# A chain of four conditional residual layers: the order of the first block's weight and x preparation

## The chip, the cores and the metric

One core of a Trainium2 chip. The metric is the device time of one execution of the whole program, in microseconds, as the median of several runs. Engines are named PE (TensorE), ACT (ScalarE), DVE (VectorE), POOL (GpSimd) and SP (SyncE, which here only issues DMAs).

## The reference

x is (2, 2048, 512), float32. Four layers are added to it in turn; the change touches only the beginning of the first:

```python
ctx    = causal_ema(x, tau_ctx)
wg     = sigmoid(concat([x, ctx]) @ Wg.T + bg)      # Wg: (512, 1024)
gated  = x * wg
h1     = gelu(x @ Wn1.T + bn1)                      # Wn1: (128, 512)
mod    = 0.5 + sigmoid(h1 @ Wn2.T + bn2)
traces = [causal_ema(gated * mod[..., d], tau_raws[d]) for d in range(2)]
# temporal = blend of the traces; gate = sigmoid(temporal @ Wtemp.T + btemp)
# soma = gelu(x @ Wsoma.T + bsoma); out = layernorm((soma * gate) @ Wout.T)
```

The running average of x and the product with the context half of Wg can change places, since both are linear. So the kernel forms u = Wg[:, 512:] x, scans u over time, and adds v = Wg[:, :512] x.

## The kernel before, in words

**Tiling.** 4096 tokens are cut into 8 blocks of 512. x is held turned: 4 chunks of 128 features on the partitions by 512 tokens. A product of a 512 x 512 weight is four chunks of 128 output features, each one PSUM bank of 128 x 512, made of four input chunks.

**Precision.** Each operand is split into a high part (rounded to the fp32r format by ACT) and a low part (the rest, made by DVE), and each product is three matmuls: high by high, high by low, low by high (`product`, lines 605 to 612). One output chunk is thus 12 matmuls. So before a weight can be used it is loaded, turned by PE in 128 x 128 pieces (`turn`, L616, four pieces to a bank), read by ACT (L1010, `w_hi`), then by DVE (L1341, `w_lo`). `prepare` on PE, ACT and DVE does this for one chunk, with the banks pm0 to pm3 in rotation.

**Order.** Every engine has its own program in order, written out by hand; semaphores tie them together. Nothing is planned at run time. PE's program for block 0 (lines 761 to 782): turn the four x tiles of 128 tokens into banks pt0 and pt1 in rotation (`turn_x`, L643); turn Wn1 (`prepare(WN1)`); then `first_products`: the four high by high matmuls of h1 (L660), the 16 turns of the four chunks of the context weight (WGC), the other eight matmuls of h1 with the turn of the small vectors between them (L664, L666, L670), and u chunk 0 (lines 673 to 677). Then u chunks 1 to 3 with the turns of the x half of Wg (WGX) behind them:

```python
BEHIND_U = [[(WGX, [0])], [(WGX, [1, 2])], [(WGX, [3])], []]
```

The mod product stands behind u1 and its turns. After `ready(WGX)`, which waits for all low parts of WGX, come the v chunks with the turns of Wsoma and Wtemp behind them, the soma chunks, and from there the steady order of the blocks (`step`, lines 751 to 759). The last two layers follow in `step2`.

ACT reads each turned x tile twice: into x_h (high part, `x_high`) and into x_t (plain copy, `xcopy`), L1036 to L1041; then Wn1's high part stands between the two reads of the last tile (lines 1163 to 1168). Behind them come the four WGC high parts, the copy of the vectors, and gelu of h1. DVE makes the low part of each x tile from x_t and x_h in SBUF (L1348), then those of Wn1 and WGC, then that of h1, the constants, and the scans of u (L1363) with the low parts of WGX behind each.

**Loads.** SP issues all large loads of block 0 (lines 325 to 341): four x tiles, Wn1, WGC in one piece of 1 MB, eight small vectors, WGX, Wsoma, the transposing load of block 1's x (`turn_x(1)`, L284), Wtemp and so on. Wg is (512, 1024): a row tile is 128 output features by 512 inputs, 256 KB, of either half. The turned chunk k of a weight holds input features k for all outputs, so each chunk needs all four row tiles. POOL issues six small loads (biases, time constants, indices) once x tile 3 has landed (L487).

Of the kernel before, what the change touches and what calls it, by code (L numbers as in the profile page):

```python
# [5 lines left out]
P = 128  # L6
# [16 lines left out]
def residual_chain_kernel(nc: bass.Bass, t: dict, out: bass.AP):  # L23
# [23 lines left out]
    with ExitStack() as ctx:  # L47
# [3 lines left out]
        def sem(name):  # L51
            return ctx.enter_context(nc.semaphore(name))
# [74 lines left out]
        small_in, wide_in = sem("small_in"), sem("wide_in")  # L127
        weight_in = [sem(f"weight_in{n}") for n in range(6)]
        idx_in = sem("idx_in")

# [97 lines left out]

        BEHIND_U = [[(WGX, [0])], [(WGX, [1, 2])], [(WGX, [3])], []]
        BEHIND_V = [[(WSOMA, [0, 1])], [(WSOMA, [2, 3])], [(WTEMP, [0, 1])], [(WTEMP, [2, 3])]]  # L230

        def w_dest(n, k):
            if n == WN1:
                return (w[:, :, :].rearrange("p a b -> p (a b)") for w in (wn1_h, wn1_l))
            h, lo, at = [None, (wg_h, wg_l, NC), (wg_h, wg_l, 0), (ws_h, ws_l, 0), (wt_h, wt_l, 0),
                         (wo_h, wo_l, 0)][n]
# [30 lines left out]
        def _(sp):  # L267
            def load_weight(n):
                _, src, raw = L0W[n]
                if n == WTEMP:  # L270
                    sp.wait_ge(w_turned, W_BEFORE[WGC] + 4)
                if n == WOUT:
                    sp.wait_ge(w_turned, W_BEFORE[WTEMP] + 4)
                sp.dma_start(raw[:, :, :], src).then_inc(weight_in[n], 16)
# [43 lines left out]
            def store_n(j):  # L318
# [162 lines left out]
        def _(pool):  # L481
# [122 lines left out]
        def _(pe):  # L604
# [15 lines left out]
            def out_cols(m):  # L620
                return slice(m * P, (m + 1) * P)

            def prepare(n, chunks):
                pe.wait_ge(weight_in[n], 16)
                raw = L0W[n][2]
                for k in chunks:
                    c = W_BEFORE[n] + k
                    if c >= 4:
                        pe.wait_ge(w_hi, c - 3)
                        pe.wait_ge(w_lo, c - 3)  # L630
                    pieces = ([raw[:, 0, out_cols(q)] for q in range(4)] if n == WN1 else
                              [raw[:, q, out_cols(k)] for q in range(4)])
                    turn(pm[c % 4], pieces).then_inc(w_turned, 1)
# [9 lines left out]
            def turn_x(k):  # L643

                pe.wait_ge(x_in[k] if k < 2 else first_in[k - 2], 16)
                if k >= 2:
                    pe.wait_ge(xcopy, k - 1)
                turn(pt[k % 2], [x_first(k)[:, out_cols(c)] for c in range(NC)]).then_inc(tx_done, 1)

# [3 lines left out]
            def first_products():  # L653

                pairs = of_x(wn1_h, wn1_l, 0, slice(0, H))
                pe.wait_ge(x_high, TILES)
                pe.wait_ge(xcopy, TILES - 1)
                pe.wait_ge(w_hi, 1)
                for q, (ah, al, bh, bl) in enumerate(pairs):
                    nc.tensor.matmul(pt[0][:, :], ah, bh, start=(q == 0), stop=False)  # L660
                prepare(WGC, range(NC))
                pe.wait_ge(xlo, TILES)
                for ah, al, bh, bl in pairs:
                    nc.tensor.matmul(pt[0][:, :], ah, bl, start=False, stop=False)  # L664
                pe.wait_ge(small_in, 16 * len(vectors))
                nc.tensor.matmul(pc[0][:, 0:ROWS], h1[0:ROWS, 0:P], ident[0:ROWS, 0:ROWS],  # L666
                                 is_transpose=True).then_inc(rows_turned, 1)
                pe.wait_ge(w_lo, 1)
                for q, (ah, al, bh, bl) in enumerate(pairs):
                    last = nc.tensor.matmul(pt[0][:, :], al, bh, start=False, stop=(q == NC - 1))  # L670
                last.then_inc(h1_mm, 1)
                pe.wait_ge(xcopy, TILES)
                for q, pair in enumerate(of_x(wg_h, wg_l, NC, out_cols(0))):
                    pe.wait_ge(w_hi, W_BEFORE[WGC] + q + 1)
                    pe.wait_ge(w_lo, W_BEFORE[WGC] + q + 1)
                    last = product(u_bank[0][:, :], [pair], start=(q == 0), stop=(q == NC - 1))
                last.then_inc(u_mm, 1)

# [81 lines left out]

            pe.wait_ge(setup_done, 1)
            for k in range(TILES):
                turn_x(k)
            prepare(WN1, [0])
            first_products()
            for m in range(NC):
                if m == 1:
                    pe.wait_ge(rows_copied, 1)
                if m > 0:
                    u_chunk(0, m)  # L770
# [233 lines left out]
        def _(act):  # L1004
            def prepare(n, chunks):
                for k in chunks:
                    c = W_BEFORE[n] + k
                    hi, _ = w_dest(n, k)
                    act.wait_ge(w_turned, c + 1)
                    nc.scalar.activation(hi, pm[c % 4][:, :], ACT.Identity, scale=W_SCALE[n]).then_inc(w_hi, 1)  # L1010

# [23 lines left out]

            def first_x(k, dest, done):  # L1036

                tok = slice(k * P, (k + 1) * P)
                act.wait_ge(tx_done, k + 1)
                src = pt[k % 2][:, :].rearrange("p (c q) -> p c q", c=NC)  # L1040
                nc.scalar.activation(dest[:, :, tok], src, ACT.Identity).then_inc(done, 1)  # L1041

# [128 lines left out]
            nc.scalar.activation(col_all[:, :], pc[0][:, 0:ROWS], ACT.Identity).then_inc(rows_copied, 1)  # L1171
            act.wait_ge(rows_copied, 1)
# [159 lines left out]
        def _(dve):  # L1332
            def f32(ap):
                return ap.bitcast(F32)

            def prepare(n, chunks):
                for k in chunks:
                    c = W_BEFORE[n] + k
                    hi, lo = w_dest(n, k)
                    dve.wait_ge(w_hi, c + 1)  # L1340
                    nc.vector.scalar_tensor_tensor(lo, pm[c % 4][:, :], W_SCALE[n], f32(hi), ALU.mult,  # L1341
                                                   ALU.subtract).then_inc(w_lo, 1)
# [5 lines left out]
            def x_lo_part(k):  # L1348

                tok = slice(k * P, (k + 1) * P)  # L1350
                dve.wait_ge(xcopy, k + 1)
                nc.vector.tensor_tensor(x_l[:, :, tok], x_t[:, :, tok], f32(x_h[:, :, tok]),
                                        ALU.subtract).then_inc(xlo, 1)

# [429 lines left out]
```

## Time and profile before

| what | value |
|---|---|
| runs shown, median (lowest to highest of 3) | 757.39 us (757.36 to 757.73) |
| profiled execution, own time | 755.23 us |
| profiled execution, span | 753.3 us |
| PE busy | 743.6 us (99%), 3421 matmuls and turns |
| DVE busy | 534.3 us (71%) |
| ACT busy | 366.7 us (49%) |
| POOL busy | 113.4 us (15%) |

Times inside the profile count from the start of the span. A line of the page's slices gives PE nine tenths or more in all slices but the first and the last, which have seven. Matmuls overlap in the pipeline: one of 128 x 512 lasts about 0.4 us but the next starts about 0.23 us later, so PE's order of starts says more than its busy time. In a timeline, neighbours of one kind are merged (x4 stands for four instructions), and a bracket gives the idle time ahead and what ended it. SP's rows are the time that issuing a DMA takes, not the transfer; the DMA view gives the time from issue to landing.

### The profile page before, as it was taken

How to read it: one execution, taken by the hardware profiler on the slowest of the kernel's cores; microseconds unless marked ns; L12 is line 12 of the kernel's file. 1: busy time of each engine (PE TensorE's matmuls, PEld its weight loads, DVE VectorE, ACT ScalarE, POOL GpSimd, SP SyncE). 2: the span in 40 equal slices, each digit the busy share in tenths (PEclk: the TensorE clock that was granted, in tenths of full speed). 3: DMA queues.
4: the chain of work that ended last, by engine and by line, in shares of the span. 5: the costliest groups of instructions: out<-in, count | busy, mean ns of one | idle time of the engine just before them, and what ended most of it. 6: DMA issues, size and time to landing. Idle time of an engine off the chain costs nothing. (4 is left out here: it accounts for less than half of the span.)

```text
span 753.3 us, 10450 instructions
## 1 busy us (share of the span) xinstructions
PE 743.6 (99%) x3421; PEld 606.2 (80%) x3421; DVE 534.3 (71%) x786; ACT 366.7 (49%) x550; POOL 113.4 (15%) x222
## 2 busy tenths in 40 slices
PE   7999999999999999999999999999999999999997
PEld 6888888888888888888888788878888888888885
DVE  4598895695695595597587579866867767666645
ACT  5363346445535535535536543656564553636331
POOL 2000040031022013004004024114301021010110
PEclk9999999999999999999999999999999999999999
DMA  8964007916934953962971872526143131331002
GB/s 267 222 180 45 28 1 110 195 59 97 188 78 79 189 95 65 185 111 54 169 139 31 138 223 73 207 85 220 56 157 138 57 127 55 129 107 74 28 33 80
DMA packets 93020, 86.17 MB, mean 114 GB/s; under 512 B 61583, under 2 KB 75950, under 8 KB 90942
## 3 DMA queue, kind: packets, MB, share of 16 engines
q1 hardware_dynamic: 91614, 81.57, 45.2%
q10 hardware_dynamic: 1184, 4.23, 1.7%
q8 instruction: 15, 0.25, 0.1%
q0 software_dynamic: 192, 0.00, 0.1%
q14 instruction: 15, 0.12, 0.1%
HBM read 33.33 MB, written 25.20 MB: 78 GB/s over the span
## 5 line engine op out<-in xcount | busy, mean ns | idle before, releaser
L609 PE MATMUL pc<-x_h,wg_h 128*128 128x512 f32 x224 | 88.8, 396 | 0.0
L611 PE MATMUL pc<-x_h,wg_l 128*128 128x512 f32 x224 | 88.1, 393 | 0.0
L610 PE MATMUL pc<-x_l,wg_h 128*128 128x512 f32 x224 | 87.7, 391 | 0.0
L1421 DVE TENSOR_TENSOR_SCAN stage_b<-alpha,carry,stage_b 128x512 f32<-128x512 f32 x64 | 78.5, 1268 | 0.0
L1100 ACT ACTIVATE ctx_t<-ctx_t,col_all 128x512 f32<-128x512 f32 x32 | 23.1, 723 | 57.1 <-DVE ctx_t L1401 57.1
L609 PE MATMUL pm<-wo_h,s_h 128*128 128x512 f32 x128 | 50.7, 396 | 0.0
L611 PE MATMUL pm<-wo_h,s_l 128*128 128x512 f32 x128 | 50.6, 395 | 0.0
L610 PE MATMUL pm<-wo_l,s_h 128*128 128x512 f32 x128 | 50.6, 395 | 0.0
L726 PE MATMUL pm<-t_h,wt_l 128*128 128x512 f32 x128 | 50.6, 395 | 0.0
L724 PE MATMUL pm<-t_h,wt_h 128*128 128x512 f32 x128 | 50.5, 395 | 0.0
L725 PE MATMUL pm<-t_l,wt_h 128*128 128x512 f32 x128 | 50.3, 393 | 0.0
L609 PEld LDWEIGHTS pc<-x_h,wg_h 128*128 128x128 f32 x224 | 42.2, 188 | 9.8 <-issue 0.6
L611 PEld LDWEIGHTS pc<-x_h,wg_l 128*128 128x128 f32 x224 | 42.1, 188 | 9.4
L610 PEld LDWEIGHTS pc<-x_l,wg_h 128*128 128x128 f32 x224 | 42.1, 188 | 9.1
L503 POOL TENSOR_TENSOR newton<-mv,const 128x4 f32<-128x4 f32 x16 | 9.6, 600 | 251.5 <-DVE mv L1635 181.1
L1415 DVE SCALAR_TENSOR_TENSOR stage_b<-mod,w_blend,ctx_t 128x512 f32<-128x512 f32 x64 | 45.7, 756 | 2.4 <-DVE ctx_t L1405 1.5
L1374 DVE SCALAR_TENSOR_TENSOR gate<-gate,soma 128x512 f32<-128x512 f32 x32 | 21.9, 698 | 35.6 <-ACT gate L1055 35.6
L1106 ACT ACTIVATE t_h<-stage_b 128x512 fp32r<-128x512 f32 x32 | 20.4, 636 | 47.9 <-DVE stage_b L1428 47.7
L1055 ACT ACTIVATE gate<-pm,col_all 128x512 f32<-128x512 f32 x32 | 21.6, 688 | 45.2 <-PE pm L726 29.9
L1256 ACT ACTIVATE stage_a<-pm,nbias,rstd 128x512 f32<-128x512 f32 x16 | 11.6, 775 | 55.9 <-POOL nbias L519 55.8
L1601 DVE SCALAR_TENSOR_TENSOR s_l<-pc,seq_b,s_h 128x512 fp32r<-128x512 f32 x28 | 21.0, 750 | 24.0 <-ACT x_t L1231 24.0
L611 PE MATMUL pc<-x_h,ws_l 128*128 128x512 f32 x96 | 38.0, 396 | 0.0
(245 smaller groups left out, 1932.7 us busy)
## 6 DMA issues: line engine op xcount, KB each, us to landing
x_planes<-x_pairs SPq DMA_DIRECT2D x52, 256.0 KB, 7.4
xt_scratch<-x_t SPq DMA_DIRECT2D x8, 1024.0 KB, 10.3
n_scratch<-stage_a SPq DMA_DIRECT2D x8, 1024.0 KB, 10.1
ctx_t<-xt_scratch SPq DMA_DIRECT2D x16, 512.0 KB, 6.3
x_pairs<-n_scratch SPq DMA_DIRECT2D x14, 512.0 KB, 5.3
out_dram<-x_tok SPq DMA_DIRECT2D x28, 256.0 KB, 2.0
mod<-mod_scratch ACTq DMA_DIRECT2D x8, 512.0 KB, 3.8
stage_b<-in_L_cond_weight_dram SPq DMA_DIRECT2D x2, 1024.0 KB, 5.5
```

The costliest lines, as they stand in the source:

```text
L609: nc.tensor.matmul(acc, ah, bh, start=start and q == 0, stop=False)
L610: nc.tensor.matmul(acc, ah, bl, start=False, stop=False)
L611: last = nc.tensor.matmul(acc, al, bh, start=False, stop=stop and q == n - 1)
L724: nc.tensor.matmul(pm[m][:, :], wt_h[:, c, o], t_h[:, c, :], start=(c == 0), stop=False)
L725: nc.tensor.matmul(pm[m][:, :], wt_h[:, c, o], t_l[:, c, :], start=False, stop=False)
L726: last = nc.tensor.matmul(pm[m][:, :], wt_l[:, c, o], t_h[:, c, :], start=False, stop=(c == NC - 1))
L1055: nc.scalar.activation(gate[:, m % 2, :], pm[m][:, :], ACT.Tanh, bias=cols["btemp"][:, m:m + 1], scale=0.5).then_inc(gate_t, 1)
L1100: nc.scalar.activation(ctx_t[:, m, :], ctx_t[:, m, :], ACT.Tanh, bias=cols["bg"][:, m:m + 1], scale=0.5).then_inc(z_t, 1)
L1374: nc.vector.scalar_tensor_tensor(gate[:, m % 2, :], gate[:, m % 2, :], 1.0, soma[:, m, :], ALU.add, ALU.mult).then_inc(s_prod, 1)
L1415: nc.vector.scalar_tensor_tensor(tr[:, m % 2, :], mod[:, d, :], w_blend[:, d, m:m + 1], ctx_t[:, m, :], ALU.mult, ALU.mult).then_inc(prods, 1)
L1421: nc.vector.tensor_tensor_scan(tr[:, m % 2, :], alpha[:, 1 + d:2 + d].to_broadcast([P, BLK]), tr[:, m % 2, :], carry[:, D - d, m:m + 1], A ...
L1601: nc.vector.scalar_tensor_tensor(c_l[:, m, :], l1_bank(i, m)[:, :], seq["b1"][:, b, m:m + 1], f32(c_h[:, m, :]), ALU.add, ALU.subtract).th ...
```

## The change

- SP loads Wn1 first, then the x tiles. WGC comes as four loads of one row tile each, with a semaphore each: tiles 0 and 1 ahead of the small vectors, 2 and 3 behind them.
- A WGC chunk is now one row tile with all inputs: the four turned pieces are the four input chunks for one group of 128 outputs. So u chunk m needs only chunk m. ACT and DVE read the bank in pieces into the four input chunks of the weight (`w_bank`, `w_dest`).
- PE turns Wn1 first, then the x tiles into four banks (pt0, pt1, pc0, pc1), then chunk 0 of WGC, then all twelve matmuls of h1, chunk 1 of WGC, the small vectors (into pm0), u0, chunks 2 and 3 of WGC, u1 and so on. Two chunks of WGX stand behind each of u1 and u2.
- ACT makes only the high parts of x. DVE makes the low parts straight from the PSUM bank, and the copies x_t as well (`x_all_part`).
- POOL's small loads wait for x tile 1 instead of 3.

```diff
+        gate_in = [sem(f"gate_in{q}") for q in range(NC)]
...
-        BEHIND_U = [[(WGX, [0])], [(WGX, [1, 2])], [(WGX, [3])], []]
+        BEHIND_U = [[(WGC, [2, 3])], [(WGX, [0, 1])], [(WGX, [2, 3])], []]
...
+            if n == WGC:
+                return tuple(w[:, NC:2 * NC, k * P:(k + 1) * P] for w in (wg_h, wg_l))
...
+        def w_bank(n, c):
+            bank = pm[c % 4][:, :]
+            return bank.rearrange("p (k q) -> p k q", k=NC) if n == WGC else bank
+        def x_bank(j):
+            return [pt[0], pt[1], pc[0], pc[1]][j]
...
+            def load_gate(q):
+                _, src, raw = L0W[WGC]
+                sp.dma_start(raw[:, q, :], src[:, q, :]).then_inc(gate_in[q], 16)
+            load_weight(WN1)
             for k in range(TILES):
                 load_x(0, k)
-            load_weight(WN1)
-            load_weight(WGC)
+            load_gate(0)
+            load_gate(1)
             for (_, src), a, s in zip(vectors, firsts, sizes):
...
+            load_gate(2)
+            load_gate(3)
             load_weight(WGX)
...
-            pool.wait_ge(first_in[1], 16)
+            pool.wait_ge(x_in[1], 16)
...
             def prepare(n, chunks):
-                pe.wait_ge(weight_in[n], 16)
                 for k in chunks:
+                    pe.wait_ge(gate_in[k] if n == WGC else weight_in[n], 16)
...
+                    if c == 4:
+                        pe.wait_ge(rows_copied, 1)
...
+                              [raw[:, k, out_cols(q)] for q in range(4)] if n == WGC else
...
             def turn_x(k):
-                if k >= 2:
-                    pe.wait_ge(xcopy, k - 1)
-                turn(pt[k % 2], ...
+                turn(x_bank(k), ...
             def first_products():
-                pe.wait_ge(xcopy, TILES - 1)
-                pe.wait_ge(w_hi, 1)
+                pe.wait_ge(xcopy, 1)
+                pe.wait_ge(x_high, TILES)
+                pe.wait_ge(w_lo, 1)
                 for q, (ah, al, bh, bl) in enumerate(pairs):
                     nc.tensor.matmul(pt[0][:, :], ah, bh, start=(q == 0), stop=False)
-                prepare(WGC, range(NC))
+                    nc.tensor.matmul(pt[0][:, :], al, bh, start=False, stop=False)
                 pe.wait_ge(xlo, TILES)
...
+                last.then_inc(h1_mm, 1)
+                prepare(WGC, [1])
                 pe.wait_ge(small_in, 16 * len(vectors))
-                nc.tensor.matmul(pc[0][:, 0:ROWS], ...
+                nc.tensor.matmul(pm[0][:, 0:ROWS], ...
+            def first_u(m):
+                pe.wait_ge(w_hi, W_BEFORE[WGC] + m + 1)
+                pe.wait_ge(w_lo, W_BEFORE[WGC] + m + 1)
+                if m < 3:
+                    pe.wait_ge(xcopy, m + 2)
+                else:
+                    pe.wait_ge(ctx_scan, 1)
+                product(u_bank[m][:, :], of_x(wg_h, wg_l, NC, out_cols(m))).then_inc(u_mm, 1)
...
+            prepare(WN1, [0])
             for k in range(TILES):
                 turn_x(k)
-            prepare(WN1, [0])
+            prepare(WGC, [0])
             first_products()
...
 ACT:
-            for k in range(TILES - 1):
-                first_x(k, x_h, x_high)
-                first_x(k, x_t, xcopy)
-            first_x(TILES - 1, x_h, x_high)
             prepare(WN1, [0])
-            first_x(TILES - 1, x_t, xcopy)
-            prepare(WGC, range(NC))
+            for k in range(TILES):
+                first_x(k)
+            prepare(WGC, [0])
+            prepare(WGC, [1])
...
 DVE:
             def x_lo_part(k):
-                dve.wait_ge(xcopy, k + 1)
-                nc.vector.tensor_tensor(x_l[:, :, tok], x_t[:, :, tok], f32(x_h[:, :, tok]),
+                dve.wait_ge(x_high, k + 1)
+                nc.vector.tensor_tensor(x_l[:, :, tok], src, f32(x_h[:, :, tok]), ALU.subtract).then_inc(xlo, 1)
+            def x_all_part(k):
+                nc.vector.tensor_copy(x_t[:, :, tok], src).then_inc(xcopy, 1)
...
-            for k in range(TILES):
-                x_lo_part(k)
             prepare(WN1, [0])
-            prepare(WGC, range(NC))
+            x_lo_part(0)
+            x_all_part(0)
+            x_lo_part(1)
+            x_lo_part(2)
+            x_lo_part(3)
+            prepare(WGC, [0])
+            x_all_part(1)
+            x_all_part(2)
+            prepare(WGC, [1])
+            x_all_part(3)
             hidden_lo(0)
```

## Rows read from the trace of the kernel before

**Rows 1.** Stretches: us from:to, length, busy us (instructions) by engine, PEclk, DMA share, GB/s
```profile
5.00:10.00 5.00, 3.81 (x17) 2.89 (x16) 2.23 (x4) 4.45 (x9) 3.19 (x6) 1.00 1.04 368
...
40.00:45.00 5.00, 5.00 (x28) 4.22 (x27) 5.00 (x8) 2.47 (x5) 0.00 (x0) 1.00 0.14 38
```
**Rows 2.** PE's waits, 0 to 30 us: us in total, times, longest
```profile
PE pt L660 <- ACT wn_h L1010: 0.8, 1, 0.8
```
**Rows 3.** Timeline of SP, first 8 us: start us, us to issue
```profile
0.75 0.87 SPq L278 DMA_DIRECT2D x_tok<-in_x_dram  x2
1.66 0.91 SPq L278 DMA_DIRECT2D ctx_t<-in_x_dram  x2
2.61 0.43 SPq L274 DMA_DIRECT2D gate<-in_L_cond_Wn_dram  x1
3.08 0.43 SPq L274 DMA_DIRECT2D stage_a<-in_L_cond_Wg_dram  x1
...
7.50 11.53 SPq L284 DMA_TRANSPOSE x_pairs<-in_x_dram  x1
```
**Rows 4.** DMA issues of the first 4 us: KB each, us from issue to landing
```profile
x_tok<-in_x_dram SPq DMA_DIRECT2D x2, 256.0 KB, 2.8
...
ctx_t<-in_x_dram SPq DMA_DIRECT2D x1, 256.0 KB, 3.8
...
ctx_t<-in_x_dram SPq DMA_DIRECT2D x1, 256.0 KB, 4.4
...
gate<-in_L_cond_Wn_dram SPq DMA_DIRECT2D x1, 256.0 KB, 4.6
...
stage_a<-in_L_cond_Wg_dram SPq DMA_DIRECT2D x1, 1024.0 KB, 6.8
```
**Rows 5.** Timeline of PE, 0 to 15 us: start us, us
```profile
3.60 1.94 PE L616 MATMUL pt<-ident,x_tok 128*128 128x128 f32 x8 [3.60 <-DMA x_tok<-in_x_dram]
...
7.81 0.89 PE L616 MATMUL pm<-ident,gate 128*128 128x128 f32 x4
9.47 1.16 PE L660 MATMUL pt<-x_h,wn_h 128*128 128x512 f32 x4 [0.78 <-ACT wn_h L1010]
10.47 1.91 PE L616 MATMUL pm<-ident,stage_a 128*128 128x128 f32 x16
...
14.45 0.39 PE L609 MATMUL pt<-x_h,wg_h 128*128 128x512 f32 x1
```
**Rows 6.** Timeline of ACT, 4 to 10 us
```profile
4.72 0.60 ACT L1041 ACTIVATE x_h<-pt 128x512 fp32r<-128x512 f32 x1 [2.47 <-PE pt L616]
...
8.73 0.60 ACT L1010 ACTIVATE wn_h<-pm 128x512 fp32r<-128x512 f32 x1
```
**Rows 7.** Timeline of PE, 20 to 28 us: turns behind u1 and u2, first v matmul
```profile
20.38 1.03 PE L616 MATMUL pm<-ident,stage_b 128*128 128x128 f32 x8
...
24.70 0.60 PE L616 MATMUL pm<-ident,stage_b 128*128 128x128 f32 x4
...
27.95 0.47 PE L609 MATMUL pc<-x_h,wg_h 128*128 128x512 f32 x1
```
**Rows 8.** Timeline of ACT and DVE, 19 to 28 us: parts of the gate weight
```profile
19.25 0.67 DVE L1341 SCALAR_TENSOR_TENSOR wg_l<-pm,wg_h 128x512 fp32r<-128x512 f32 x1
...
24.16 1.77 ACT L1010 ACTIVATE wg_h<-pm 128x512 fp32r<-128x512 f32 x3 [0.59 <-ACT h L1087]
...
24.79 1.29 DVE L1341 SCALAR_TENSOR_TENSOR wg_l<-pm,wg_h 128x512 fp32r<-128x512 f32 x2 [2.93 <-ACT wg_h L1010]
...
27.19 0.67 DVE L1341 SCALAR_TENSOR_TENSOR wg_l<-pm,wg_h 128x512 fp32r<-128x512 f32 x1
```
**Rows 9.** The broadcast of `mod`: issue (timeline), landing (DMA view), first use by DVE
```profile
28.23 0.36 ACTq L1096 DMA_DIRECT2D mod<-mod_scratch  x1
...
mod<-mod_scratch ACTq DMA_DIRECT2D x1, 512.0 KB, 8.1
...
39.56 1.41 DVE L1415 SCALAR_TENSOR_TENSOR stage_b<-mod,w_blend,ctx_t 128x512 f32<-128x512 f32 x2
```

More of the change, by code:

```diff
@@ L645, in turn_x @@
                 pe.wait_ge(x_in[k] if k < 2 else first_in[k - 2], 16)
-                if k >= 2:
-                    pe.wait_ge(xcopy, k - 1)
-                turn(pt[k % 2], [x_first(k)[:, out_cols(c)] for c in range(NC)]).then_inc(tx_done, 1)
+                turn(x_bank(k), [x_first(k)[:, out_cols(c)] for c in range(NC)]).then_inc(tx_done, 1)
             def of_x(wh, wl, at, o):
@@ L655, in first_products @@
                 pairs = of_x(wn1_h, wn1_l, 0, slice(0, H))
+                pe.wait_ge(xcopy, 1)
                 pe.wait_ge(x_high, TILES)
-                pe.wait_ge(xcopy, TILES - 1)
-                pe.wait_ge(w_hi, 1)
+                pe.wait_ge(w_lo, 1)
                 for q, (ah, al, bh, bl) in enumerate(pairs):
                     nc.tensor.matmul(pt[0][:, :], ah, bh, start=(q == 0), stop=False)
-                prepare(WGC, range(NC))
+                    nc.tensor.matmul(pt[0][:, :], al, bh, start=False, stop=False)
                 pe.wait_ge(xlo, TILES)
-                for ah, al, bh, bl in pairs:
-                    nc.tensor.matmul(pt[0][:, :], ah, bl, start=False, stop=False)
+                for q, (ah, al, bh, bl) in enumerate(pairs):
+                    last = nc.tensor.matmul(pt[0][:, :], ah, bl, start=False, stop=(q == NC - 1))
+                last.then_inc(h1_mm, 1)
+                prepare(WGC, [1])
                 pe.wait_ge(small_in, 16 * len(vectors))
-                nc.tensor.matmul(pc[0][:, 0:ROWS], h1[0:ROWS, 0:P], ident[0:ROWS, 0:ROWS],
+                nc.tensor.matmul(pm[0][:, 0:ROWS], h1[0:ROWS, 0:P], ident[0:ROWS, 0:ROWS],
                                  is_transpose=True).then_inc(rows_turned, 1)
[L668 to L677, printed above, removed]
+            def first_u(m):
[6 more added lines that the diff above has]
+                product(u_bank[m][:, :], of_x(wg_h, wg_l, NC, out_cols(m))).then_inc(u_mm, 1)
             def h1_product(i):
@@ L1009, in prepare @@
                     act.wait_ge(w_turned, c + 1)
-                    nc.scalar.activation(hi, pm[c % 4][:, :], ACT.Identity, scale=W_SCALE[n]).then_inc(w_hi, 1)
+                    nc.scalar.activation(hi, w_bank(n, c), ACT.Identity, scale=W_SCALE[n]).then_inc(w_hi, 1)
             def prepare_behind(lists, m):
@@ L1034, in x_hi_part, with first_x @@
                 nc.scalar.activation(x_h[:, c, :], x_t[:, c, :], ACT.Identity).then_inc(xcopy, 1)
-            def first_x(k, dest, done):
+            def first_x(k):
                 tok = slice(k * P, (k + 1) * P)
                 act.wait_ge(tx_done, k + 1)
-                src = pt[k % 2][:, :].rearrange("p (c q) -> p c q", c=NC)
-                nc.scalar.activation(dest[:, :, tok], src, ACT.Identity).then_inc(done, 1)
+                src = x_bank(k)[:, :].rearrange("p (c q) -> p c q", c=NC)
+                nc.scalar.activation(x_h[:, :, tok], src, ACT.Identity).then_inc(x_high, 1)
             def hidden(i):
@@ L1162, in _ @@
             nc.scalar.activation(stats[:, 0, 0:1], keep[:, 0:1], ACT.Gelu)
-            for k in range(TILES - 1):
-                first_x(k, x_h, x_high)
-                first_x(k, x_t, xcopy)
-            first_x(TILES - 1, x_h, x_high)
             prepare(WN1, [0])
-            first_x(TILES - 1, x_t, xcopy)
-            prepare(WGC, range(NC))
+            for k in range(TILES):
+                first_x(k)
+            prepare(WGC, [0])
+            prepare(WGC, [1])
             act.wait_ge(rows_turned, 1)
-            nc.scalar.activation(col_all[:, :], pc[0][:, 0:ROWS], ACT.Identity).then_inc(rows_copied, 1)
+            nc.scalar.activation(col_all[:, :], pm[0][:, 0:ROWS], ACT.Identity).then_inc(rows_copied, 1)
             act.wait_ge(rows_copied, 1)
@@ L1340, in prepare @@
                     dve.wait_ge(w_hi, c + 1)
-                    nc.vector.scalar_tensor_tensor(lo, pm[c % 4][:, :], W_SCALE[n], f32(hi), ALU.mult,
+                    nc.vector.scalar_tensor_tensor(lo, w_bank(n, c), W_SCALE[n], f32(hi), ALU.mult,
                                                    ALU.subtract).then_inc(w_lo, 1)
@@ L1350, in x_lo_part @@
                 tok = slice(k * P, (k + 1) * P)
-                dve.wait_ge(xcopy, k + 1)
-                nc.vector.tensor_tensor(x_l[:, :, tok], x_t[:, :, tok], f32(x_h[:, :, tok]),
-                                        ALU.subtract).then_inc(xlo, 1)
+                dve.wait_ge(x_high, k + 1)
+                src = x_bank(k)[:, :].rearrange("p (c q) -> p c q", c=NC)
+                nc.vector.tensor_tensor(x_l[:, :, tok], src, f32(x_h[:, :, tok]), ALU.subtract).then_inc(xlo, 1)
+            def x_all_part(k):
+                tok = slice(k * P, (k + 1) * P)
+                src = x_bank(k)[:, :].rearrange("p (c q) -> p c q", c=NC)
+                nc.vector.tensor_copy(x_t[:, :, tok], src).then_inc(xcopy, 1)
             def x_lo_chunk(i, c):
```

7 lines of the change are left out of this document (2 added, 5 removed).

## The prediction, made before the changed kernel was run

> **What bounds the kernel now.** I began with the stretch table: TensorE (PE) works 5.00 us of every 5 us from 15 to 60 (the stretch 40 to 45 stands for nine; the slices of the page stay at nine tenths to the end), but 3.81 us of the stretch 5 to 10 [rows 1]. So the time can change in two ways only: PE starts its dense run earlier or later, or a new hole opens in that run. The change touches block 0's first 28 us and no arithmetic after it. Next, PE's waits: among those of the first 30 us stands one of 0.8 us, for the high part of Wn that ScalarE (ACT) makes [rows 2]. Then the timelines of SP, PE, ACT and VectorE (DVE), to see who is late behind whom.
>
> The start reads so. SP issues the four x tiles, Wn, then the gate's context weight in one piece [rows 3]; they land at about 3.5, 4.1, 1.7 + 3.8 = 5.5, 2.1 + 4.4 = 6.5, 2.6 + 4.6 = 7.2 and 3.1 + 6.8 = 9.9 us [rows 3, 4]. PE's first turn starts at 3.60, the first h1 matmul at 9.47, the first u matmul at 14.45 [rows 5]. What ends last before h1 is ACT: two copies for each x tile, then Wn's high part, 8.73 + 0.60 = 9.33 [rows 6].
>
> The granted clock reads 1.00 for 5 to 10 us too [rows 1], but turns come at two paces: eight in 1.94 us at the start, sixteen in 1.91 us from 10.47 [rows 5]. I take 0.85 us for four turns up to the last x tile, and 0.44 after it.
>
> **The change, part by part.** *Load order.* Five loads of 256 KB fill the same five slots in another order: Wn 3.5, x tiles 4.1, 5.5, 6.5, 7.2. The last x tile is 0.7 us later than before. The first gate quarter is next: the whole weight lands 9.9 - 7.2 = 2.7 us behind slot five, so a quarter 0.7, near 7.9. Bounds: 7.5 if it overlaps better, 10.0 if it comes a whole issue-to-landing time of an x tile (2.8) behind slot five [rows 4]; I take 7.9, since loads of this size land 0.6 to 1.3 us apart today.
>
> *SP's queue.* Three more loads, at 3.08 - 2.61 = 0.47 us of issue each [rows 3], push the transposing load of block 1's x from 7.50 to 8.9, and all behind it by 1.4 us. Quarters 2 and 3 are issued before that, behind the eight vector loads, and are wanted only after u0, near 15.7. The transposing load feeds the x planes of block 1, and the broadcast of `mod` lands behind those: issued at 28.23, 8.1 us to landing, so 36.3; DVE first uses it at 39.56 [rows 9]. With 1.4 us more, 37.7, and DVE 0.5 earlier, 39.0, 1.3 us are left. Cost 0; without that cover DVE's trace work would slip one for one.
>
> *POOL's six small loads* wait for x tile 1 instead of 3 and start about a microsecond earlier. Their data is wanted behind h1's gelu. Cost 0, gain 0.
>
> *Turning Wn and x.* PE: Wn 3.60 to 4.45, x0 to 5.3, x1 5.6 to 6.45, x2 6.65 to 7.5, x3 7.5 to 8.35. Four banks in place of two remove the turn's wait for a copy. ACT reads a turned bank 4.72 - 3.60 = 1.12 us after its first turn starts [rows 5, 6]: x3's high part runs 8.62 to 9.22, and h1 starts at about 9.3 where it was 9.47. **That is 0.17 us**, far less than the wait of 0.8: the later tile and the slow turns take the rest. Ends: 8.9 (fast turns from x2 on) and 9.8 (x3 half a microsecond later).
>
> *Context chunk 0* is turned in the hole ahead of h1 (8.35 to 8.8): 0.44 us that PE pays inside the dense run today.
>
> *DVE* now reads PSUM for x's low parts, and makes the four x copies. A copy out of PSUM isn't in DVE's trace; the nearest row, an operation that reads PSUM and writes the same size, takes 0.67 us [rows 8]. Bounds 0.4 and 0.7 each; I take 0.65. Only the first copy precedes h1 (done by 7.5); the others are due at u0, u1 and u2, and DVE waits for ACT in between. Cost 0. Without that cover each would stand 0.65 us in PE's way.
>
> *h1 to u0.* Today 14.45 - 9.47 = 4.98 us, with all sixteen context turns between [rows 5]. Twelve leave (chunk 0 is done, 2 and 3 go behind u0), at about 0.11 us each, 1.3 us. That leaves 3.7; one group of matmuls less is interrupted, so I take 3.6 (ends 3.4 and 3.8). u0 starts at 9.3 + 3.6 = 12.9, **1.55 us earlier**. Chunk 0's low part (about 10.5) and the second copy are there.
>
> *Behind u0 to u3.* Eight turns between products take 1.03 us, four 0.60 [rows 7]: 0.43 for a chunk. Today 4, 8, 4 turns stand behind u0, u1, u2; then 8, 8, 8. So u1 and the mod product come 1.55 - 0.43 = 1.1 us earlier, u3 0.7. Waits that the new order adds: chunks 2 and 3 get their low parts behind DVE's first scan; the one chunk there today is done at 19.25 + 0.67 = 19.9 [rows 8], so 1.1 earlier and 0.65 for the second, 19.5. u2 comes behind the eight turns and the mod product, after 20.38 + 1.03 - 1.1 = 20.3 [rows 7]: no wait.
>
> *The v products.* v0 would follow u3 at 27.95 - 0.7 = 27.25. But v0 waits for every x chunk of the gate weight, and that is a chain today as well: mod product, ACT's tanh, ACT high parts from 24.16, DVE low parts from 24.79, the third scan, the last low part 27.19 + 0.67 = 27.86, and v0 at 27.95 [rows 7, 8]. The chain moves 1.1 with the mod product. But now **two** chunks, not one, stand behind the third scan: 0.6 more. So v0 starts at 27.95 - 1.1 + 0.6 = 27.45: **0.5 us earlier**, with 0.2 us of new idle on PE.
>
> From there every step waits for PE's work or has cover, so 0.5 us is kept to the end. Against the profiled execution: span 753.3 becomes 752.8, its own time 755.23 becomes 754.7. The median of the runs shown is 2.16 us above that execution, and I carry that over: 757.39 - 0.5 = **756.9 us**.
>
> **The rivals.** *B, more is kept.* If x2 and x3 are already turned at the fast pace, h1 starts at 8.9; with 3.4 us to u0, v0 comes 0.5 + 0.4 + 0.2 = 1.1 earlier: 756.3. For: the fast pace sets in about where x3 is turned. Against: today's four turns of Wn, from 7.81, still took 0.89 us where four fast ones take 0.60 [rows 5, 7]. Over 1.5 us needs an earlier landing too. Chance 0.23, of it 0.07 beyond 1.5 us.
>
> *C, nothing is kept.* x3 lands half a microsecond later than its slot says, or another DVE operation (0.6) enters the chain ahead of v0: 757.4. For: v0 hangs on a chain today, and the change lengthens it. Against: the slots hold equal sizes. Chance 0.19.
>
> *D, slower: the quarters don't overlap.* Place: chunk 0 is turned ahead of h1, so a late first quarter holds up all of PE, where today the weight comes behind four h1 matmuls. If quarters landed 2.8 us apart, the first came at 10.0 and h1 at about 10.55: 1.25 late. The fourth came at 18.4 where PE wants it at 17.35: 1.05 more. Net -0.5 + 2.3 = 1.8 slower: 759.2. It costs one for one from a first quarter later than 8.9 on. Against it: today's loads of that size land 0.6 to 1.3 us apart, and the whole weight 2.7 us behind them [rows 3, 4]. Chance 0.07.
>
> The Trainium skill bears on D: its page "DMA: Bandwidth & Descriptors" (section with the fixed and the variable cost of a DMA) gives each DMA some 2 us of fixed cost beside its bytes, which speaks against cutting one load in four. Paid one after the other it would bring D; the rows of today's loads show it overlapped.
>
> **How the numbers follow.** The forecast (0.2 to 0.8 us kept; own range 756.5 to 757.3) has 0.51, B 0.23, C 0.19, D 0.07. A measurement of this kernel tells about 0.2% from no change, 1.5 us. Faster by more: B's far part, 0.07. Slower by more: D, 0.07. Within: 0.86. The range leaves out D and B's far end and takes in C with the bounds of h1's start: 755.7 to 758.0.
>
> **What would show it.** First h1 matmul near 9.3 behind ACT's high part of x3; first u matmul near 12.9; eight context turns between u0 and u1; v0 near 27.45 behind a DVE low part, with about 0.2 us of PE idle before it; after 30 us no PE wait that isn't there today. Wrong if h1 starts after 9.8 (C, or D if a gate quarter released it), if u0 starts before 12.4 (B), or if PE waits for DVE's trace work after 50 us (`mod` late).

## The result, and the profile after

The changed kernel takes 754.51 us (median of 7 runs, 753.31 to 754.93) beside 757.36 us for the kernel before (7 runs, 755.16 to 757.73, taken in turn with it): ratio 0.9968, 95% interval 0.9956 to 0.9979. That is 2.85 us less where the forecast was 0.5, and lies below the range. The profiled execution took 753.31 us, its span is 751.4 us; before they were 755.23 and 753.3. One thing is needed to read these numbers: runs of the kernel before fall into two groups, near 755.4 and near 757.4 us, and 6 of the 7 that stand beside the changed kernel are in the upper one.

The timeline of PE answers [rows 5, 7]:

```profile
3.60 1.09 PE L635 MATMUL pm<-ident,gate 128*128 128x128 f32 x4 [3.60 <-DMA gate<-in_L_cond_Wn_dram]
4.48 2.09 PE L635 MATMUL pt<-ident,x_tok 128*128 128x128 f32 x8
6.37 1.39 PE L635 MATMUL pc<-ident,ctx_t 128*128 128x128 f32 x8
7.60 0.60 PE L635 MATMUL pm<-ident,stage_a 128*128 128x128 f32 x4
8.54 0.47 PE L680 MATMUL pt<-x_h,wn_h 128*128 128x512 f32 x1 [0.35 <-issue]
...
12.07 0.50 PE L628 MATMUL pt<-x_h,wg_h 128*128 128x512 f32 x1
...
26.27 0.40 PE L630 MATMUL pt<-x_h,wg_l 128*128 128x512 f32 x1
26.73 0.47 PE L628 MATMUL pc<-x_h,wg_h 128*128 128x512 f32 x1
```

Wn is turned first, then x without a gap, then chunk 0 of the context weight. h1 starts at 8.54 (9.47 before, 9.3 forecast), u0 at 12.07 (14.45, 12.9 forecast), v0 at 26.73 (27.95, 27.45 forecast). The last u3 matmul starts 0.46 us ahead of v0 where neighbours stand 0.23 apart: a new hole of 0.23 us, which the forecast had as 0.2. The stretch 5 to 10 us, which had 3.81 us of PE work [rows 1], now reads:

```profile
5.00:10.00 5.00, 4.65 (x26) 3.88 (x24) 4.48 (x8) 3.10 (x6) 3.60 (x10) 1.00 0.77 274
```

Ahead of h1 it is still ACT that ends last, now with the high part of x tile 3 (timeline of ACT): 7.36 + 1.08 = 8.44.

```profile
7.36 1.08 ACT L1060 ACTIVATE x_h<-pc 128x512 fp32r<-128x512 f32 x2 [0.15 <-PE pc L635]
```

Ahead of v0 it is DVE's last low parts, behind the third scan (timeline of DVE): 25.37 + 1.26 = 26.63.

```profile
24.18 1.27 DVE L1385 TENSOR_TENSOR_SCAN ctx_t<-alpha,carry,pc 128x512 f32<-128x512 f32 x1
25.37 1.26 DVE L1358 SCALAR_TENSOR_TENSOR wg_l<-pm,wg_h 128x512 fp32r<-128x512 f32 x2
```

The loads overlapped. In the DMA view the two x tiles that SP issues third and fourth and the first two gate quarters take 4.1 and 4.4 us from issue to landing (medians of two); of those the last x tile and quarter 0:

```profile
ctx_t<-in_x_dram SPq DMA_DIRECT2D x1, 256.0 KB, 4.2
...
stage_a<-in_L_cond_Wg_dram SPq DMA_DIRECT2D x1, 256.0 KB, 4.3
```

Issued at about 2.6 and 3.1 us, they land at 6.8 and 7.4, where the forecast's slots said 7.2 and 7.9.

v0 is 1.22 us earlier, but the span is 1.9 us shorter: 0.7 us come from behind v0. 0.6 of them are a hole of PE near 508 us, of which the forecast did not speak. In the kernel before its row among PE's waits is

```profile
PE pm L616 <- ACT stage_a L1112: 0.4, 1, 0.4
```

and in the changed kernel's answer there is none. What it costs is read from the starts of the same instructions, in the kernel before and then in the changed one (timelines of PE):

```profile
507.86 0.39 PE L611 MATMUL pc<-x_h,wg_l 128*128 128x512 f32 x1
508.64 0.66 PE L616 MATMUL pm<-ident,x_t 128*128 128x128 f32 x4 [0.40 <-ACT stage_a L1112]
509.06 0.48 PE L858 MATMUL pm<-ws_h,h_h 128*128 128x512 f32 x1
...
506.51 0.39 PE L630 MATMUL pc<-x_h,wg_l 128*128 128x512 f32 x1
506.74 0.60 PE L635 MATMUL pm<-ident,x_t 128*128 128x128 f32 x4
507.10 0.48 PE L877 MATMUL pm<-ws_h,h_h 128*128 128x512 f32 x1
```

The changed kernel is ahead by 1.35 us at the first of these and by 1.96 at the third: 0.6 us. It keeps that lead to the end. The last 0.1 us is lead gained between 493 and 507 us; what made it is open.

### The profile page after: what moved, and what is told of

Same layout as the page of the kernel before. It is cut to its first block, busy times and chain, and to the rows that moved or that the text cites. A ratio compares the mean times of both kernels' runs of the same rounds, so it can differ in the third digit from the quotient of the medians.

```text
span 751.4 us, 10452 instructions
## 1 busy us (share of the span) xinstructions
PE 742.9 (99%) x3421; PEld 605.6 (81%) x3421; DVE 536.7 (71%) x790; ACT 364.8 (49%) x546; POOL 113.2 (15%) x222
## 4 chain that ended last, share of the span: by engine, by line
PE 98%; DVE 1%; DMA 0%; issue 0%; ACT 0%; DVEq 0%; ACTq 0%
PE pc L630 13%; PE pc L628 13%; PE pc L629 13%; PE pm L628 6%; PE pm L629 6%; PE pm L630 6%; PE pt L628 6%; PE pt L630 6%; PE pt L629 6%; PE pm L747 4%; PE pm L746 4%; PE pm L745 4%; PE pm L635 3%; PE pt L635 3%; PE pm L877 1%; PE pm L878 1%
```

## The experiments

Each experiment ran beside runs of the kernel before on the same chip (one of three); ratios are to these. Their medians were 755.68 (35 runs; beside e1 to e4), 755.78 (29; e5 to e8), 755.51 (23; e9 to e11) and 755.64 (17; e12). With e1 and the first comparison these are 123 runs of one kernel, of which 45 took over 756.9 us.

### Is the early pace of TensorE part of the result? (e1, e2, e3, e5, e6)

The theory: turns and matmuls run at a lower pace until some time in the first 15 us, which differs from run to run, and the upper group are runs in which it lasts longest. e1 is the kernel before and e5 the changed kernel, both unedited. e2 is the kernel before, and e3 the changed one, with PE kept at work ahead of the first load:

```diff
             setup_done ...
+            for _ in range(8):
+                nc.tensor.matmul(pm[3][:, 0:P], ident[:, :], ident[:, :], is_transpose=True)
             ...
```

e6 is the kernel before with the same eight turns, and three more in each of two gaps:

```diff
+            fill(8)
             for k in range(TILES):
+                if k == 1:
+                    fill(3)
                 turn_x(k)
             prepare(WN1, [0])
+            fill(3)
             first_products()
```

> The kernel before, unchanged, for a second trace and for its spread. The runs of it shown so far lie at 755.2 (the profiled one, fast turns from 8.4 us on) and at 757.0 to 757.7 us. Theory P (pace): the time at which TensorE's fast pace sets in differs from run to run, so a slower execution has slow turns and matmuls beyond 9 us and its first u matmul later than 14.45, by as much as its span is longer. Rival H (holes): the start is the same in all executions to 0.3 us and the difference lies in holes of PE later on, such as the one of 0.56 us near 508. Ratio to itself 1.000 within 0.002 by both.

Measured: 757.28 us (755.45 to 758.51, 12 runs, 9 of them above 756.9), ratio 1.0013 (1.0002 to 1.0025). The profile was taken of a run of 758.44 us. Its timeline of PE:

```profile
9.98 2.05 PE L660 MATMUL pt<-x_h,wn_h 128*128 128x512 f32 x4 [0.78 <-ACT wn_h L1010]
11.82 3.46 PE L616 MATMUL pm<-ident,stage_a 128*128 128x128 f32 x16
...
17.36 0.39 PE L609 MATMUL pt<-x_h,wg_h 128*128 128x512 f32 x1
```

The same instructions as in [rows 5]: the four h1 matmuls take 2.05 us for 1.16, the sixteen turns 3.46 for 1.91, and u0 starts 2.9 us later. Nothing waits for a transfer in this part. Ahead of it PE did wait, 0.86 us for x tile 2, whose turn starts 0.43 us later than in the profile of before; so of the 2.9 us some 0.4 are a late landing, and 2.4 arise between h1 and u0. The span is 3.2 us longer. The full pace comes at about 8.4 us in the profile of before and at 15.0 here (read off the single turns and matmuls). The stretch table has

```profile
10.00:15.00 5.00, 5.00 (x19) 4.52 (x20) 2.58 (x4) 1.90 (x4) 0.94 (x6) 1.00 0.98 284
```

PE is busy all of it, with 19 matmuls where the profile of before has 31, and yet the granted clock reads 1.00 in both. The clock record that the trace keeps says why: its first entry, at the full level (2.4 GHz), starts 8.39 us into the span of before and 14.99 us into this one, just where the pace changes. Ahead of that entry nothing is recorded, and the column counts what isn't recorded as 1.00. The pace is thus TensorE's clock: the full level from that entry on, and ahead of it, by its pace, the low one (1.2 GHz), for which the trace has no entry of its own: matmuls of 128 x 512 start 0.43 us apart there (e5) and 0.23 behind it. So for the start the 1.00 of this column, in [rows 1] too, doesn't show the clock.

This unedited kernel comes out at 1.0013 of itself, with an interval that leaves out 1: 9 of its 12 runs are in the upper group, and 10 of the 35 beside it. So the share of that group differs from one set of runs to another, for a reason that is open, and differences of about 1 us are not settled by such intervals.

> Before, with eight turns of the identity into a scratch bank on PE between 1.5 us and the first x tile (3.6 us); the data path is the same. P: the fast pace sets in before h1 in every run; 755.0 (754.3 to 755.7), 2 us faster than the median of before, and the runs spread less. H: the turns lie in idle time and nothing follows: 757.2, within 0.3 of before.

Measured: 755.43 us (754.86 to 757.47, 11 runs, 2 in the upper group), ratio 0.9997 (0.9987 to 1.0007). The full pace ahead of h1 in every run, which was expected, did not come: 2 of 11 beside 10 of 35 is no clear drop. In its profile the clock record starts at 9.59 us, no earlier than before.

> The kernel before with turns of the identity into a scratch bank wherever PE stands idle in its start: eight ahead of the first x tile, three between x tiles 1 and 2, three ahead of h1. Its data path and order are those of before. P: no run in the group near 757.3; all between 754.8 and 755.8, median 755.3. Rival: the groups are no matter of PE's idle time; a third or more of the runs still lie near 757.3.

Measured: 755.20 us (754.62 to 756.04, 12 runs, none in the upper group), ratio 0.9990 (0.9981 to 0.9999). Work that computes nothing takes the upper group away, here and in e12 below (24 runs, none): the group goes with the pace. Only one run of that group was profiled (e1). With work ahead of the first load and in the gaps the clock record starts at 6.32 us (7.32 in e12). In the order before, turns ahead of the load alone did not do it in e2's profile.

> The changed kernel with the same eight turns ahead. P: 753.4 (752.7 to 754.0), about 1 us faster than the changed kernel's median of 754.5 and 1.2 to 1.6 us faster than the kernel before with the same turns: that difference is the order's own worth. H: 754.5 within 0.3, and 2.7 us faster than the kernel before with the turns.

Measured: 753.51 us (752.85 to 755.16, 11 runs), ratio 0.9975 (0.9966 to 0.9984). In its profile, of its fastest run (752.85 us), the clock record starts at 5.19 us, h1 at 8.07, u0 at 11.61, v0 at 26.25:

```profile
26.25 0.47 PE L628 MATMUL pc<-x_h,wg_h 128*128 128x512 f32 x1
```

> The changed kernel, unchanged, beside the kernel before on one chip. Theory P (TensorE's fast pace sets in at a time that differs from run to run, and the order before, with two idle stretches of PE in its start, often gets it late): the changed kernel's runs lie in one group, 753.3 to 755, median 754.4, while those of the kernel before fall in two, near 755.4 and near 757.3, so that the gain is 1.0 against the first and 2.9 against the second group. Rival (the order alone, the same in all runs): both spread alike and the difference is 1.9 us, that of the two first profiles, in every run.

Measured: 754.77 us (753.52 to 756.11, 12 runs), ratio 0.9977 (0.9966 to 0.9988). The profile, of the run of 756.11 us, shows that the changed kernel can start late too (timeline of PE):

```profile
6.38 1.11 PE L635 MATMUL pt<-ident,x_tok 128*128 128x128 f32 x4 [0.73 <-DMA x_tok<-in_x_dram]
...
9.94 0.77 PE L680 MATMUL pt<-x_h,wn_h 128*128 128x512 f32 x1
...
14.56 0.50 PE L628 MATMUL pt<-x_h,wg_h 128*128 128x512 f32 x1
```

x tile 1 landed late, PE waited 0.73 us, the low pace lasted to 12.3 us (7.1 in the other profile of the same kernel, by the clock record), and h1 and u0 start 1.4 and 2.5 us later than there. Yet none of its 19 runs took over 756.9 us.

### What makes the hole near 508 us? (e7, e12)

In the kernel before, rows of DVE and POOL near the hole:

```profile
504.16 0.18 DVE L1442 BATCH_NORM_AGGREGATE mv<-stats 128x2 f32<-128x6 f32 x1 [0.53 <-DVE stats L1439]
...
506.88 0.69 DVE L1621 TENSOR_TENSOR h_l<-h,h_h 128x512 fp32r<-128x512 f32 x1 [2.53 <-ACT h_h L1251]
...
506.94 0.68 POOL L518 TENSOR_TENSOR rstd<-newton,const 128x4 f32<-128x4 f32 x1
```

The statistics step of the layer norm starts 0.38 us late (0.53 us of idle instead of 0.15) with its input ready. POOL's chain behind it is late by that, its last step falls on a DVE operation and takes 0.68 us instead of 0.20, ACT's use of it is late, and PE waits. In the changed kernel the late start is absent, and its DVE program has four more instructions. So e7 adds four to the kernel before that compute nothing; e12 is e6 with the same four.

```diff
+            for k in range(TILES):
+                nc.vector.memset(mv[:, k, 0:1], 0.0)
```

> The kernel before with four small memsets (128x1, into a statistics tile written later) added to DVE's first instructions, as many instructions as the change adds to DVE. Theory I: the hole of 0.56 us in PE near 508 us comes from a DVE statistics step of block 7 that starts 0.38 us late at a fixed place in DVE's instruction stream, after which POOL's rstd step falls together with a DVE operation and takes 0.68 instead of 0.20 us; moved by four instructions the late start goes to another place, so no hole over 0.1 us there. Rival S (the hole depends on when block 0 ends, or on the new order): the hole stays at 0.5 to 0.6 us.

Measured: one run, 755.01 us. The same rows:

```profile
504.27 0.18 DVE L1442 BATCH_NORM_AGGREGATE mv<-stats 128x2 f32<-128x6 f32 x1 [0.15 <-DVE stats L1439]
...
507.04 0.20 POOL L518 TENSOR_TENSOR rstd<-newton,const 128x4 f32<-128x4 f32 x1
...
507.32 0.69 DVE L1623 TENSOR_TENSOR h_l<-h,h_h 128x512 fp32r<-128x512 f32 x1 [2.87 <-ACT h_h L1251]
```

The late start is gone, POOL's step takes 0.20 us and ends ahead of the DVE operation, and PE has no wait there. So the hole goes with the number of instructions in DVE's program, and not with the new order of block 0. Over all profiles: it is there in the five with before's count of 786 DVE instructions (before, e1, e2, e6, and e10, which has the new order) and in none of the nine with 790. Why the late start sits at that place wasn't tried.

> The kernel before with PE's idle time at the start filled by turns of the identity and with the four DVE memsets: pace and hole are then as in the changed kernel with its eight turns (753.5), and what is left between the two is the order's own worth. Theory: the hole of 0.6 us near 508 us is gone, median 754.6 (754.2 to 755.0), no run beyond 756.5; the order alone is then worth 1.1 us. Rival: the hole moves elsewhere and costs the same there; 755.2, and the order is worth 1.7 us.

Measured: 754.46 us (753.98 to 755.27, 12 runs), ratio 0.9980 (0.9969 to 0.9991). Against e6 that is 0.74 us by the medians, of different chips; in the two profiles e6's PE falls 0.66 us further behind at the hole. With the start filled and the hole gone on both sides, what is left between e12 and e3 is the new order, nearly alone (e3 has eight turns where e12 has fourteen, and its clock record starts 2.1 us earlier): 0.95 us by the medians, 0.4 by the ratios, whose intervals overlap, and 1.6 at v0 by the profiles, of which e3's is of its fastest run. In e12:

```profile
27.85 0.47 PE L609 MATMUL pc<-x_h,wg_h 128*128 128x512 f32 x1
```

By these three readings the order is worth 0.4 to 1.6 us (1.1 was expected). And the order of before, with the start filled and the hole gone, is about as fast (754.46) as the changed kernel without filling (754.51, 754.77).

### What carries the change's own gain? (e4, e9, e10)

e4 loads and turns Wn behind x again, with all else as changed:

```diff
-            load_weight(WN1)
             for k in range(TILES):
                 load_x(0, k)
+            load_weight(WN1)
...
-            prepare(WN1, [0])
             for k in range(TILES):
                 turn_x(k)
+            prepare(WN1, [0])
```

> The changed kernel with one part undone: Wn is loaded and turned behind the x tiles again (the quarters, the four banks, DVE's copies and the order of u stay). By the prediction's own sum Wn's place is worth little: Wn then lands in slot five (about 7.0), its turns and its two parts stand ahead of h1: turned by 7.9, high part 8.1 to 8.7, low part 8.7 to 9.4, h1 at 9.4 where it was 8.5 in the changed kernel: 0.9 us lost, 755.4 (754.9 to 755.9). P adds that the denser start also brings the fast pace: PE starts on the first tile at 3.6 in both, so no more is lost. Rival: Wn's place is the whole gain: 757.

Measured: 754.79 us (754.03 to 755.18, 11 runs), ratio 0.9987 (0.9978 to 0.9995). h1 waits for DVE's low part of Wn (timeline of PE):

```profile
9.82 0.47 PE L680 MATMUL pt<-x_h,wn_h 128*128 128x512 f32 x1 [0.65 <-DVE wn_l L1358]
```

In the trace h1 is 1.0 later than in e8 (below), where the full pace came at the same time, 9.2 us: the 0.9 that was expected. The median is below the expected range, though, and that of the changed kernel, 754.77. What loading Wn first is worth stays open.

e9 loads the context weight in one piece, on which all four chunks wait:

```diff
-            load_gate(0)
-            load_gate(1)
+            _, src, raw = L0W[WGC]
+            sp.dma_start(raw[:, :, :], src).then_inc(gate_in[0], 16)
...
-            load_gate(2)
-            load_gate(3)
...
-                    pe.wait_ge(gate_in[k] if n == WGC else weight_in[n], 16)
+                    pe.wait_ge(gate_in[0] if n == WGC else weight_in[n], 16)
```

> The changed kernel with the context weight loaded in one piece of 1 MB again, ahead of the vectors; everything else stays, so chunk 0 waits for all of it. Theory O (the order's worth is that h1 starts as soon as the last x tile is split, behind a quarter that lands with it): the whole lands near 6.75 + 2.7 = 9.5 us, chunk 0 is turned by 10.0, h1 starts near 10.1 where it was 8.5 to 8.8; 1.3 to 1.6 us slower than the changed kernel, 756.1. Rival: the quarters are no help, h1 starts at 8.8 all the same, since the pieces of one load land together with those of four.

Measured: 755.99 us (754.66 to 758.26, 10 runs), ratio 1.0002 (0.9987 to 1.0017): the gain is gone, as expected. PE waits 1.57 us for the weight ahead of h1:

```profile
9.97 0.66 PE L633 MATMUL pm<-ident,stage_a 128*128 128x128 f32 x4 [1.57 <-DMA stage_a<-in_L_cond_Wg_dram]
10.38 0.48 PE L678 MATMUL pt<-x_h,wn_h 128*128 128x512 f32 x1
```

This order turns chunk 0 ahead of h1, where before the weight came behind four h1 matmuls. So e9 shows that the new order needs the quarters; what they would be worth in the old one wasn't tried.

e10 turns x into two banks, as before; ACT makes the plain copies and DVE takes the low parts from SBUF:

```diff
-            return [pt[0], pt[1], pc[0], pc[1]][j]
+            return pt[j % 2]
...
+                if k >= 2:
+                    pe.wait_ge(xcopy, k - 1)
...
+                nc.scalar.activation(x_t[:, :, tok], src, ACT.Identity).then_inc(xcopy, 1)
...
-                nc.vector.tensor_tensor(x_l[:, :, tok], src, f32(x_h[:, :, tok]), ALU.subtract).then_inc(xlo, 1)
+                nc.vector.tensor_tensor(x_l[:, :, tok], x_t[:, :, tok], f32(x_h[:, :, tok]),
+                                        ALU.subtract).then_inc(xlo, 1)
```

> The changed kernel with one part undone: x is turned into two banks, ACT makes the plain copies right behind each high part, and DVE makes the low parts from SBUF. Theory O: two ACT operations per tile, 0.97 us, stand in a row again; the last tile's high part runs about 8.6 to 9.2 and h1 starts near 9.25 instead of 8.5 to 8.8; 0.4 to 0.7 us slower, 755.1. Rival: x's landing bounds the start, ACT's copies lie in gaps between tiles, and h1 stays within 0.15 us.

Measured: 756.54 us (754.74 to 757.82, 10 runs), ratio 1.0005 (0.9993 to 1.0018). The turn of the last x tile waits for ACT's copy:

```profile
5.95 1.11 PE L635 MATMUL pt<-ident,x_tok 128*128 128x128 f32 x4 [0.32 <-DMA x_tok<-in_x_dram]
...
8.33 1.09 PE L635 MATMUL pt<-ident,ctx_t 128*128 128x128 f32 x4 [0.35 <-ACT x_t L1063]
...
10.16 0.77 PE L682 MATMUL pt<-x_h,wn_h 128*128 128x512 f32 x1
```

From the first of these rows to h1 it takes 4.21 us, and 3.56 in e5, whose x tile 1 was late as well and whose pace up to h1 is the same: four banks, together with the copies taken off ACT, are worth 0.65 us, as expected. The median is 1.4 us above the expected 755.1, though. That was not foreseen: without the four copies on DVE the count is that of before again, and the hole near 508 us is back; and the full pace came late, at 11.8 us in the profile.

### What holds v0? (e8, e11)

The forecast said: the two low parts behind the third scan. e8 takes one of them away from there:

```diff
-        BEHIND_U = [[(WGC, [2, 3])], [(WGX, [0, 1])], [(WGX, [2, 3])], []]
+        BEHIND_U = [[(WGC, [2, 3])], [(WGX, [0, 1, 2])], [(WGX, [3])], []]
```

> The changed kernel with three chunks of the x half of the gate weight behind u1 and one behind u2, instead of two and two. By the prediction's chain the two low parts behind the third scan hold v0: here only one stands behind it, but the mod product, on which the chain hangs, comes one chunk (0.4 us) later: PE's idle time ahead of v0 falls from 0.23 to under 0.1 us, v0 0.2 us earlier against the first h1 matmul; the time moves by 0.2 us at most, 754.3. Rival: v0 waits for something else, the hole of 0.23 stays, or grows by 0.4 with the mod product.

Measured: 754.58 us (754.00 to 755.45, 10 runs), ratio 0.9982 (0.9972 to 0.9992). The hole ahead of v0 grew from 0.23 to 0.66 us: the rival was right, the forecast's account was not. Timeline of DVE:

```profile
23.86 1.88 DVE L1358 SCALAR_TENSOR_TENSOR wg_l<-pm,wg_h 128x512 fp32r<-128x512 f32 x3 [3.37 <-ACT wg_h L1029]
25.66 1.27 DVE L1385 TENSOR_TENSOR_SCAN ctx_t<-alpha,carry,pc 128x512 f32<-128x512 f32 x1
26.85 0.66 DVE L1358 SCALAR_TENSOR_TENSOR wg_l<-pm,wg_h 128x512 fp32r<-128x512 f32 x1
```

All four low parts are made behind ACT's tanh for `mod` wherever they stand among the scans; three turned chunks ahead of the mod product only make the tanh later. e11 goes for that: the changed kernel with the eight turns of e3, and ACT makes the high parts of the first two chunks ahead of the tanh.

```diff
+            prepare_behind(BEHIND_U, 1)
             mod_tanh(0)
-            prepare_behind(BEHIND_U, 1)
```

> The changed kernel with two additions: eight turns of the identity on PE ahead of the first tile, as before, and ACT makes the high parts of the first two x chunks of the gate weight ahead of the mod product's tanh instead of behind it. Corrected chain theory: v0 hangs on the number of low parts that DVE still has to make after that tanh, whatever stands behind the third scan; with two of four made ahead of it the hole of 0.23 us ahead of v0 goes (under 0.05). 753.3 (752.6 to 753.8), about 1.3 faster than the changed kernel. Rival: v0's wait is for the third scan, tied to u2, and the hole stays.

Measured: 753.07 us (752.63 to 754.46, 6 runs), ratio 0.9957 (0.9940 to 0.9973), the lowest of all medians and clear of the kernel before. Against the changed kernel with the same eight turns (e3, 753.51) it is 0.44 lower, which the overlapping intervals don't settle. Timelines of DVE and PE:

```profile
20.50 1.26 DVE L1360 SCALAR_TENSOR_TENSOR wg_l<-pm,wg_h 128x512 fp32r<-128x512 f32 x2
...
23.36 1.28 DVE L1387 TENSOR_TENSOR_SCAN ctx_t<-alpha,carry,pc 128x512 f32<-128x512 f32 x1 [1.59 <-PE pc L630]
24.55 1.26 DVE L1360 SCALAR_TENSOR_TENSOR wg_l<-pm,wg_h 128x512 fp32r<-128x512 f32 x2
...
26.55 0.39 PE L630 MATMUL pt<-x_h,wg_l 128*128 128x512 f32 x1
26.78 0.39 PE L628 MATMUL pc<-x_h,wg_h 128*128 128x512 f32 x1
```

Two low parts are done before the third scan is due, and v0 follows u3 by 0.23 us: no hole, as expected.

## Why the prediction was wrong

**The step that failed** is the last of the sum: "The median of the runs shown is 2.16 us above that execution, and I carry that over". The profiled execution of before was one of the lower group, the median one of the upper, and what lies between is the pace of the first 15 us. That is no offset that stays: the new order changes it. For the changed kernel it was 754.51 - 753.31 = 1.20, and the profiled run was the fastest of its seven.

That is 0.96 of the 2.4 us by which the forecast is too high. The other 1.4 lie in the profiled execution itself, 754.7 forecast and 753.31 measured, and two more terms failed there. The start was mis-sized: "That is 0.17 us" for h1 was 0.93, and v0 came 1.22 earlier, not 0.5, which is 0.72 of it. And "a new hole opens" was the only change allowed for in the dense run, where an old hole of 0.6 closed. That 754.7 lies by the changed kernel's medians (754.51, 754.77) is luck: it was a forecast for one execution of the lower group.

**The same mistake** is in "I take 0.85 us for four turns up to the last x tile, and 0.44 after it". Two paces were seen, but taken as a property of the kernel; they are one of the execution. Rival B named the mechanism (x2 and x3 at the fast pace: h1 8.9, v0 1.1 earlier). The profile of after has it in part: the clock record starts at 7.08 us, among these eight turns, which take 1.39 us; h1 is at 8.54, v0 1.22 earlier. But B was priced as a case of the changed kernel alone, not as something that before's own runs differ by.

**Of the first comparison's 2.85 us**, estimated from medians: the upper group costs the kernel before 757.36 - 755.20 (e6) = 2.16 us, the late pace costs the changed kernel 754.51 - 753.51 (e3) = 1.0; the difference is 1.16. The hole near 508 us is 0.74 (e6 to e12), and the order itself 0.95 (e12 to e3). These are differences along one chain of medians, so that they add up is no check; they come from different chips, and by the ratios e3 and e5 hardly differ (0.9975, 0.9977). An order's worth of 0.5, as forecast, is within what the ratios allow. Beside kernels before of which fewer were in the upper group, e5's gain is 1.0 by the medians.

**The hole near 508 us** was among PE's waits all along, as one of 0.4 us, but behind the 30 us that [rows 2] covers. That a change in the number of instructions can close an old hole was in no step.

**h1**: 0.76 earlier than forecast. In e8, where turns had the low pace up to about 9.2, h1 starts at 8.83: so, estimated from one profile each, some 0.45 are the transfers, which landed up to half a microsecond ahead of the slots and left no gap between turns, and the other 0.3 the pace. What ends last is ACT's high part of x3, as forecast.

**What held**: h1 to u0 took 3.53 us (3.6 forecast), and u0 to v0 14.66 (27.45 - 12.9 = 14.55). v0's new hole is 0.23 (0.2). The quarters overlap, so D fell: quarter 0 landed some 0.6 us behind the last x tile (7.4 and 6.8), where D put 2.8. (By the prediction's own landing times, today's loads land up to 1.4 us apart, not 1.3; nothing rests on it.) e9 shows that the new order needs them. The cover of `mod` held with 2.9 us to spare (issued at 26.96, 8.4 to landing, used at 38.29), more than the 1.3 forecast. The copies on DVE cost nothing. Of v0's chain the number was right and the reason wrong: e8 and e11 show that the tanh, not the third scan, sets when the low parts can begin.

**What stays open**: what makes the full pace come at 5 us in one run and at 15 in another (in the three latest profiles, e1, e5 and e10, PE waits for an x tile ahead of it, and so it does in e9, where the pace came at 7.9); why the upper group has 6 of 7 and 9 of 12 runs in some sets and less than a third in others; why one DVE instruction starts 0.38 us late at its place; what Wn's place is worth (e4); and the size of the order's own gain.

## What to carry to other kernels

Where runs of one kernel fall into two groups, find out which group the profiled execution is in before an offset between it and the median is carried over: look for equal instructions that take two durations. A short wait late in the trace of before belongs in the forecast too, since a shift by a few instructions can remove it or bring it back. To price a change of order below 0.2%, compare it with the start filled on both sides, and run the unedited kernel beside itself: here it came out at 1.0013. And ask which engine's step makes the work available, not only which operations stand in front of it.

## What was not expected of the hardware

**The pace of TensorE's start.** In fourteen profiles the clock record's first entry, at the full level, starts between 5.19 (e3, filled) and 14.99 us (e1) of the span, and the full pace with it. The Trainium skill, page "TensorE: Matmul & The Clock Gate" (Part 1: The HAM clock gate), says that the same kernel shows different counts of slow matmuls from run to run. These traces agree: 8.4 us in one profile of the kernel before and 15.0 in the other. The column of the granted clock reads 1.00 ahead of the first entry too.

**POOL beside DVE.** POOL's step takes 0.20 us alone, and 0.68 when it starts 0.06 us behind a DVE operation with two inputs in SBUF; it ends at 507.62, 0.05 after that operation (507.57). The Trainium skill, page "SBUF — State Buffer" (SBUF: two separate sides), says that DVE and GpSimd share a pair of ports as a lock, and that the one that comes second stands still until the other is done. The two rows agree with it.

**Landing.** The second x tile of the changed kernel came in time in some profiles and made PE wait 0.73 and 0.65 us in two others (e5, e11), with the same loads in the same order.
